# Four raw weight buffers and an earlier spreading of the decay products; the outcome's projection as three fp32r products

### What does this kernel compute?

```python
def layer(x, ...):                      # x: 8 sequences x 512 tokens x 256, fp32
    xn = layernorm(x)                   # over the 256 features, no gain
    return x + attention(xn) + ffn(xn)

def attention(x):                       # H = 16 heads of DK = 16
    q, k, v = (x @ W.T split in heads for W in (Wq, Wk, Wv))
    k = k / max(norm(k), 1e-12);  k_bar = mean(k, features)
    rho = (1 - sigmoid(W_lambda*k_bar + b_lambda)) * sigmoid(W_gamma*k_bar + b_gamma)
    for t in tokens:                    # per sequence and head
        S = rho_t * S + (1 - rho_t) * outer(v_t, k_t)
        y_t = q_t @ S
    return y @ Wo.T                     # the "projection of the outcome"

def ffn(x):                             # 1024 hidden, 8 experts, top 2
    comb = top-2 softmax weights of x @ router_w.T + router_b, summing to 1
    f(w1, b1, w2, b2) = gelu(x @ w1.T + b1) @ w2.T + b2
    return f(shared weights) + sum over e of comb[:, e] * f(weights of expert e)
```

### What does the change do?

Pieces that VectorE splits are loaded to four buffers, in the space of `mem` that the gates of attention use until `rho_ready`, so SyncE issues the first four loads after that signal, and each later load when the piece four before it is split. Two `hl` buffers stay. The pieces are dealt as 4, 2, 4, 2, 2 and ten times 3 over units 0 to 14. The 16 spreading DMAs go from SyncE (units 4 to 11) to GpSimd's queue, ahead of its loop and as soon as the rows are stored. The clearing is cut into 8 DMAs, issued in units 5 to 12. `Wo` and the outcome are cut into halves: ScalarE writes the high half, VectorE the low one, and `project` is six fp32r matmuls per tile in place of two fp32 ones. The diff, cut to its core:

```diff
-SPLITS = (3, 1, 3, 2, 1, 4) + (3,) * (NS - 6)
+SPLITS = (4, 2, 4, 2, 2) + (3,) * (NS - 6)
+AHEAD = 4
...
-        yT = sb("yT", [P, KD, P])
+        yT_hi, yT_lo = (sb(n, [P, KD, P], F32R) for n in ("yT_hi", "yT_lo"))
+        wo_hi, wo_lo = (sb(n, [P, KD, D], F32R) for n in ("wo_hi", "wo_lo"))
...
+        wo_raw = yb[0][:, :, :]
+        raw_later = [mem[:, m * PW:(m + 1) * PW] for m in range(AHEAD)]
...
             def load_piece(n):                      # SyncE
                 if n < PIECES * (NE + 1):
-                    wait(sp, w_split, n - 1)
-                    sp.dma_start(raw_part(n), piece_of(n)).then_inc(later_in[n % 2], 16)
...
-            load_piece(SPLIT)
-            load_piece(SPLIT + 1)
+                    wait(sp, w_split, max(SPLIT, n - AHEAD + 1))
+                    sp.dma_start(by_half(n, raw_later[n % AHEAD]), piece_of(n)).then_inc(later_in[n % AHEAD], 16)
+
+            sp.wait_ge(rho_ready, 2)
+            for n in range(SPLIT, SPLIT + AHEAD):
+                load_piece(n)
...
-                    load_piece(n + 2)
+                    load_piece(n + AHEAD)
                     n += 1
-                if i == 4:
-                    sp.wait_ge(rows_stored, 32)
-                if 4 <= i < 12:
-                    for a, h in heads[2 * (i - 4):2 * (i - 3)]:
-                        sp.dma_start(to_head[h][:, :, R_P + a * P:R_P + (a + 1) * P],
-                                     of_head[a * HH + h].unsqueeze(1).broadcast_to([NT, DK, P])).then_inc(
-                            prod_spread, 16)
-                if i == 12:
-                    sp.dma_start(out_tiles[:, :, :], zeros[:, 0, :].unsqueeze(1).broadcast_to([P, NT, D])).then_inc(
+                if 5 <= i < 5 + B:
+                    own = slice(NC * (i - 5), NC * (i - 4))
+                    sp.dma_start(out_tiles[:, own, :], zeros[:, 0, :].unsqueeze(1).broadcast_to([P, NC, D])).then_inc(
                         out_cleared, 16)
...
             pool.wait_ge(kp_cleared, 2)             # GpSimd
+            pool.wait_ge(rows_stored, 32)
+            for a in range(KD):
+                for h in range(HH):
+                    pool.dma_start(to_head[h][:, :, R_P + a * P:R_P + (a + 1) * P],
+                                   of_head[a * HH + h].unsqueeze(1).broadcast_to([NT, DK, P])).then_inc(prod_spread, 16)
...
                 if t == 0:                          # ScalarE, load_tile
                     act.wait_ge(rho_ready, 2)
+                    act.wait_ge(w_split, PIECES * (NE + 1))
...
             def project(t):                         # TensorE
-                pe.wait_ge(yT_ready, t + 1)
-                for k in range(KD):
-                    last = pe.matmul(ps_y[:, D:2 * D], yT[:, k, :], wo_sb[:, k, :], start=(k == 0), stop=(k == KD - 1))
-                last.then_inc(out_ps, 1)
+                pe.wait_ge(yT_lo_ready, t + 1)
+                split_product(ps_y[:, D:2 * D], [((yT_hi[:, k, :], yT_lo[:, k, :]), (wo_hi[:, k, :], wo_lo[:, k, :]))
+                                                 for k in range(KD)]).then_inc(out_ps, 1)
...
+            def outcome_low(t):                     # VectorE, first thing in the unit after the tile's
+                dve.wait_ge(yT_ready, t + 1)
+                if t == 0:
+                    dve.wait_ge(wo_lo_ready, 1)
+                wait(dve, out_ps, t)
+                dve.tensor_tensor(yT_lo[:, :, :], ps_y[:, 0:D].rearrange("p (k t) -> p k t", k=KD),
+                                  yT_hi[:, :, :].bitcast(F32), ALU.subtract).then_inc(yT_lo_ready, 1)
...
-                if i < NS:
+                if i < len(SPLITS):
                     for n in range(SPLIT + sum(SPLITS[:i]), SPLIT + sum(SPLITS[:i + 1])):
                         split(n)
```

More of the change, by code:

```diff
@@ L115, in layer_kernel @@
         idrep = sb("idrep", [P, UH * P])
-        wo_sb = sb("wo_sb", [P, KD, D])
         lg = sb("lg", [P, NT, NE])
@@ L211, in layer_kernel @@
         raw_in, w_stored = sems("raw_in0", "raw_in1"), sems("w_stored0", "w_stored1")
-        later_in, later_stored = sems("later_in0", "later_in1"), sems("later_stored0", "later_stored1")
+        later_in, later_stored = [sem(f"later_in{m}") for m in range(AHEAD)], sems("later_stored0", "later_stored1")
         w_cast, w_split, b1_in, b2_in = sems("w_cast", "w_split", "b1_in", "b2_in")
@@ L226, in layer_kernel @@
             "kp_ready", "qs_ready", "vp_ready", "y_ps", "kvst_ps", "stmp_done", "S_half", "S_ready")
-        yT_ready, out_ps, res_done = sems("yT_ready", "out_ps", "res_done")
+        yT_ready, yT_lo_ready, out_ps, res_done = sems("yT_ready", "yT_lo_ready", "out_ps", "res_done")
+        wo_hi_ready, wo_lo_ready = sems("wo_hi_ready", "wo_lo_ready")
         summed = sem("summed")
@@ L244, in piece_of, with by_half @@
             return w_all[e, :, q * PW:(q + 1) * PW]
[L246 to L249, removed]
+        def by_half(n, to):
+            return to.rearrange("p (k f) -> p k f", k=KD) if n % PIECES < PIECES // 2 else to
         def tile_of(i):
@@ L266, in _ @@
                     sp.dma_start(rows_bc[:, :], row.broadcast_to([P, R_ALL])).then_inc(small_in, 16)
-                    sp.dma_start(wo_sb[:, :, :], wo).then_inc(small_in, 16)
+                    sp.dma_start(wo_raw, wo).then_inc(small_in, 16)
                     sp.dma_start(b1f[:, :], b1[0]).then_inc(small_in, 16)
@@ L294, in load_piece @@
                 if n < PIECES * (NE + 1):
-                    wait(sp, w_split, n - 1)
-                    sp.dma_start(raw_part(n), piece_of(n)).then_inc(later_in[n % 2], 16)
-            of_head = prod_d.rearrange("(n k) t -> k n t", k=H)
-            to_head = rec_d.rearrange("n (h r) w -> h n r w", r=DK)
-            heads = [(a, h) for a in range(KD) for h in range(HH)]
-            load_piece(SPLIT)
-            load_piece(SPLIT + 1)
+                    wait(sp, w_split, max(SPLIT, n - AHEAD + 1))
[3 more added lines that the diff above has]
+                load_piece(n)
             n = SPLIT
@@ L368, in load_raw @@
                     wait(pool, w_split, n - 1)
-                    pool.dma_start(raw_part(n), piece_of(n)).then_inc(raw_in[n % 2], 16)
+                    pool.dma_start(by_half(n, raw[n % 2][:, :]), piece_of(n)).then_inc(raw_in[n % 2], 16)
             def split(n):
@@ L423, in add_sequence @@
                 pool.wait_ge(res_done, NC * (b + 1))
-                pool.wait_ge(out_cleared, 16)
+                pool.wait_ge(out_cleared, 16 * B)
                 wait(pool, added, 32 * (A0 + NC * (b + 1) - NS))
@@ L443, in _ @@
             pool.wait_ge(kp_cleared, 2)
+            of_head = prod_d.rearrange("(n k) t -> k n t", k=H)
+            to_head = rec_d.rearrange("n (h r) w -> h n r w", r=DK)
+            pool.wait_ge(rows_stored, 32)
[3 more added lines that the diff above has]
+                                   of_head[a * HH + h].unsqueeze(1).broadcast_to([NT, DK, P])).then_inc(prod_spread, 16)
             tile = 0
@@ L604, in outcome_out @@
                 wait(act, out_ps, t)
-                act.activation(yT[:, :, :], ps_y[:, 0:D].rearrange("p (k t) -> p k t", k=KD), ACT.Copy)\
+                act.activation(yT_hi[:, :, :], ps_y[:, 0:D].rearrange("p (k t) -> p k t", k=KD), ACT.Copy)\
                     .then_inc(yT_ready, 1)
@@ L628, in _ @@
                 if i == 0:
+                    act.activation(wo_hi[:, :, :], wo_raw, ACT.Copy).then_inc(wo_hi_ready, 1)
                     act.wait_ge(z_ready, 2)
@@ L772, in outcome @@
                 wait(pe, res_done, t)
-                pe.wait_ge(yT_ready, t) if t else None
+                wait(pe, yT_lo_ready, t)
                 if c:
@@ L1056, in output @@
                 if k == 0:
-                    dve.wait_ge(out_cleared, 16)
+                    dve.wait_ge(out_cleared, 16 * B)
                     for m in range(MC):
                         dve.wait_ge(meta_in[m], 16)
+                if k == 0:
+                    dve.wait_ge(wo_lo_ready, 1)
                 wait(dve, added, 32 * (k - 1))
@@ L1070, in split @@
                     dve.wait_ge(w_split, SPLIT)
-                dve.wait_ge(later_in[n % 2], 16 * ((n - SPLIT) // 2 + 1))
+                of = raw_later[n % AHEAD]
+                dve.wait_ge(later_in[n % AHEAD], 16 * ((n - SPLIT) // AHEAD + 1))
                 if n < SPLIT + 2:
@@ L1075, in split @@
                     dve.wait_ge(later_stored[n % 2], 16 * ((n - SPLIT) // 2))
-                dve.tensor_copy(hl[n % 2][:, 0:PW], raw[n % 2][:, :]).then_inc(w_cast, 1)
+                dve.tensor_copy(hl[n % 2][:, 0:PW], of).then_inc(w_cast, 1)
                 dve.wait_ge(w_cast, n + 1)
-                dve.tensor_tensor(hl[n % 2][:, PW:2 * PW], raw[n % 2][:, :], hl[n % 2][:, 0:PW].bitcast(F32),
-                                  ALU.subtract).then_inc(w_split, 1)
+                dve.tensor_tensor(hl[n % 2][:, PW:2 * PW], of, hl[n % 2][:, 0:PW].bitcast(F32), ALU.subtract)\
+                    .then_inc(w_split, 1)
```

(13 more changed lines are left out.)

### What does the profiler show before the change?

The page is one execution under the profiler, slowest core; times in us unless marked ns, Lnnn a source line. Parts: engine busy times, 40 slices in busy tenths (PEclk is TensorE's granted clock), DMA queues, the critical chain, the costliest instruction groups (busy, mean ns, idle before and its releaser), DMA issues.

```text
span 1023.9 us, 20806 instructions
## 1 busy us (share of the span) xinstructions
PE 889.7 (87%) x8228; PEld 849.7 (83%) x8228; DVE 662.3 (65%) x1010; ACT 445.2 (43%) x878; POOL 473.3 (46%) x427
## 2 busy tenths in 40 slices
PE   2878869965578875799999999999999999999995
PEld 2778769955577875699999999999999999999995
DVE  6544367832253526487988988978789788883331
ACT  4666555522223332254454444544544445444451
POOL 5365560077750010134564654745547556464433
PEclk9989979987788897799999999999999999999998
DMA  9998975576777697656877876676686665663420
GB/s 318 151 359 331 384 261 178 167 152 130 125 170 197 189 318 283 229 161 207 264 200 241 224 235 182 186 251 185 187 267 210 224 187 142 163 198 97 62 31 1
DMA packets 105680, 206.00 MB, mean 201 GB/s; under 512 B 23840, under 2 KB 69424, under 8 KB 101488
## 3 DMA queue, kind: packets, MB, share of 16 engines
q1 hardware_dynamic: 64176, 104.33, 34.6%
q0 software_dynamic: 26688, 40.81, 18.7%
q10 hardware_dynamic: 14720, 59.52, 15.8%
HBM read 132.37 MB, written 78.26 MB: 206 GB/s over the span
## 4 chain that ended last, share of the span: by engine, by line
PE 78%; DMA 8%; issue 7%; DVE 3%; ACT 2%; ACTq 0%; SPq 0%; POOLq 0%; POOL 0%; DVEq 0%
PE ps_low L643 13%; PE ps_low L645 12%; PE ps_low L644 12%; PE ps_o L747 10%; PE ps_o L748 10%; PE ps_o L749 10%; DMA b1f<-b 4%; PE ps_y L786 3%; PE ps_y L756 2%; DMA rec_d<-mem 2%; PE ps_x L703 2%; PE ps_s L794 1%; PE ps_y L778 1%; DMA rec<-wkvq 1%; DMA xg<-xs 1%
## 5 line engine op out<-in xcount | busy, mean ns | idle before, releaser
L643 PE MATMUL ps_low<-xT_hi,wf 128*128 128x256 f32 x880 | 260.4, 296 | 80.9 <-issue 59.0
L582 ACT ACTIVATE g_sb<-ps_low,b1f 128x256 f32<-128x256 f32 x440 | 183.0, 472 | 263.3 <-PE ps_low L645 250.8
L434 POOL DMA_INDIRECT out<-yb,meta_all x78 | 144.3, 1850 | 249.8 <-DVE yb L1064 172.7
L645 PE MATMUL ps_low<-xT_hi,wf 128*128 128x256 f32 x880 | 254.5, 289 | 0.0
L644 PE MATMUL ps_low<-xT_lo,wf 128*128 128x256 f32 x880 | 254.2, 289 | 0.0
L747 PE MATMUL ps_o<-wf,g_hi 128*128 128x256 f32 x880 | 252.9, 287 | 0.8 <-DVE yb L1061 0.8
L748 PE MATMUL ps_o<-wf,g_hi 128*128 128x256 f32 x880 | 247.5, 281 | 0.0
L643 PEld LDWEIGHTS ps_low<-xT_hi,wf 128*128 128x128 f32 x880 | 175.3, 199 | 86.9 <-issue 63.9
L749 PE MATMUL ps_o<-wf,g_lo 128*128 128x256 f32 x880 | 247.4, 281 | 0.0
L644 PEld LDWEIGHTS ps_low<-xT_lo,wf 128*128 128x128 f32 x880 | 175.2, 199 | 0.0
L645 PEld LDWEIGHTS ps_low<-xT_hi,wf 128*128 128x128 f32 x880 | 174.3, 198 | 0.0
(11 more groups left out here) (172 smaller groups left out, 1318.3 us busy)
## 6 DMA issues: line engine op xcount, KB each, us to landing
mem<-decay_d ACTq DMA_DIRECT2D x32, 1024.0 KB, 5.5
wf<-wsp SPq DMA_DIRECT2D x64, 512.0 KB, 5.7
wsp<-hl SPq DMA_DIRECT2D x44, 512.0 KB, 6.9
rec<-rec_d ACTq DMA_DIRECT2D x32, 640.0 KB, 7.3
rec_d<-mem SPq DMA_DIRECT2D x8, 2048.0 KB, 9.4
raw<-w_all SPq DMA_DIRECT2D x44, 256.0 KB, 7.4
wsp<-hl POOLq DMA_DIRECT2D x20, 512.0 KB, 6.0
raw<-w_all POOLq DMA_DIRECT2D x28, 256.0 KB, 7.2
```

What stands on the lines that cost most here:

```text
L434: pool.indirect_dma_start(out[:, :], id_of(k, h), yb[k % 2][:, h, :], None, bounds_check=TOK - 1, oob_is_err=False, compute_op=ALU.add)\
L582: act.activation(g_sb[:, j, :], low[:, j // 2, (j % 2) * U:(j % 2 + 1) * U], ACT.Gelu_apprx_tanh, bias=b1f[:, j:j + 1]).then_inc(gelu_done, 1)
L643: pe.matmul(dst, lh, rh, start=(k == 0), stop=False)
L645: last = pe.matmul(dst, ll, rh, start=False, stop=(k == n - 1))
```

### How fast was the old version?

| what | value |
|---|---|
| median of 3 runs | 1030.76 us |
| the profiled execution, its time / its span | 1025.81 us / 1023.9 us |
| mean granted TensorE clock | 0.946 |
| TensorE matmul busy | 889.7 us, 87% of the span |
| VectorE / ScalarE / GpSimd busy | 662.3 / 445.2 / 473.3 us |
| VectorE idle before the cast `hl<-raw` (44 of them), ended by the load of `raw` | 121.8 us |
| `raw<-w_all` from SyncE, issue to landing, median | 7.4 us |
| `wsp<-hl` from SyncE, issue to landing, median | 6.9 us |
| DMA share of the 16 engines, 206 to 284 us | 0.74 |

### Faster or slower?

Faster: a run takes 3.5% less time than it did.

The changed kernel takes 993.24 us (median of 10 runs, 990.04 to 999.48) against 1030.25 us (10 runs); the ratio is 0.9648, 95% interval 0.9613 to 0.9683, so about 36 us faster. The profiled execution took 1000.15 us (span 998.2 us), a little more than the slowest of the ten, against 1025.81 us (span 1023.9 us) before: the two traces differ by 26 us where the medians differ by 37 us.

A forecast was written before the change was run, and what follows sets the result against it. TensorE waits for VectorE in the shared stage and is itself the bound in attention. The terms -29 - 15 + 8 - 5 = -41 us gave 990 us, range 968 to 1012 us.

The forecast's parts named there:

- Units 8 to 14 fall from 16.1 to 12 us each, -29 us: Shared stage, 283.74 to 396.66 us: load leaves VectorE's wait, spreading leaves SyncE's queue; seven units at about 12 us, -29 us.
- From 206 to 284 us the scatters stay and keep half of the idle time, -15 us: Shared stage: GpSimd's scatters still crowd the DMA engines, so only 15 of TensorE's 36 idle us are gained.
- The later start of the loads and four pieces over two store buffers cost 8 us: Start, units 0 and 2: loads wait for the gates' end, four pieces share two store buffers; partly hidden, +8 us.
- The projection gives 5 us and VectorE's extra subtraction hides: Attention stage, 32 tiles: 0.88 us instead of 1.03 us each, -5 us; the subtraction falls where VectorE waits for ScalarE.
- The way to the other side, about 1039 us, with a store wait in full and late gathers: Store wait replaces load wait in full, burst delays scatters and first gathers: about 1039 us; chance 0.04 of over 0.5% slower.

### Why the prediction came near, and where its reasons failed

The forecast was 990 us within 968 to 1012 us, and the kernel takes 993.24 us. The main cause of the gain is that the 16 DMAs that spread the decay products no longer go out two in each of eight units, but in one burst. With them put back on SyncE, two in each of units 4 to 11, and all else changed, the kernel took 1019.26 us (ratio to before 0.9876 against 0.9648), so this part is worth 23 of the 36 us on top of the others. On GpSimd but still two at a time, among the scatters of sorted rows, the kernel took 1017.60 us (0.9837); in one burst on GpSimd behind the scatters, 998.74 us (0.9689). Two at a time they cost 36 to 38 us between unit 5 and unit 15, whichever engine issued them; one burst costs about 19 us, in unit 2 or in unit 11. In the traces VectorE waits for its stores in both cases.

This part needs the others: made alone in the kernel before the change, it gave 9 us (1021.32 us, 0.9913). And why two at a time cost more is open. Company with the scatters is one reason that the trace suggests (133 GB/s moved there with the pairs among them), but not the only one: with the pairs on SyncE, 22 of the 36 us were lost in units 8 to 14 (107.1 against 84.7 us), nearly all of it after the last scatter.

Point by point:

- *Units 8 to 14 fall from 16.1 to 12 us each, -29 us, because the load leaves the wait and the spreading leaves SyncE's queue.* The size was right: 12.1 us each, -28 us. Both parts of the reason show up in it: with the spreading back on SyncE these units take 107.1 us instead of 84.7 us, and with two raw buffers 90.3 us, together 28 us. Whether it is SyncE's queue that counts, or only that the spreading is gone from these units, no run tells. For the whole stretch the queue is not the cause: between the starts of unit 5 and unit 15 the kernel takes 185.5 us with the spreading on SyncE and 187.1 us with it on GpSimd two at a time, against 149.1 us with the early burst. Over the whole kernel loading four ahead instead of two is worth 9 to 10 us (1006.31 us with two).
- *From 206 to 284 us the scatters stay and keep half of the idle time, -15 us.* Units 5 to 7 gave 14 us (78.2 to 64.4 us). The share of one half was a guess that came out; the gain is the spreading's, as with it back on SyncE these units take 78.4 us again. They are still dear, 21.5 us each: the DMA engines have a busy share of 1.01 there at 150 GB/s.
- *The later start of the loads and four pieces over two store buffers cost 8 us.* This is the step that failed. The later start costs 5 us, but unit 2 takes 31.9 us instead of 10.5 us, so start and units 2 to 4 together lose 28 us in the trace. The 4 MB of spreading are issued from 173 to 183 us, a store then lands after 10.0 us in the median, and all four pieces of unit 2 wait for stores, 22.4 us in all. I had the burst only in the sentence on the other side, as a threat to the scatters, and not as a load on the unit in which it runs. With the spreading elsewhere unit 2 takes 12.6 to 12.8 us, which puts 19 us on the burst.
- *Left out of the sum: the hand-over to the experts.* With no pieces in unit 15 SyncE reaches the loads of the first expert's weights 1.2 us before VectorE begins that unit's low halves of the hidden layer instead of 12.4 us after, and TensorE's wait for these weights falls from 13.9 us to 0.6 us, part of it passing to the wait for the bias loaded behind them (2.5 to 7.8 us). The stretch from unit 15 to the first expert output takes 44.0 us instead of 51.3 us. With the old dealing of pieces alone put back, three of them in unit 15, the kernel took 1008.82 us (0.9767), 12 us more, and this stretch 53.8 us: the second largest part of the gain, and the prediction did not see it.
- *The projection gives 5 us and VectorE's extra subtraction hides.* Over 31 outputs the kernel gained 4.3 us (488.5 to 484.2 us); with the projection alone undone it took 1001.31 us (0.9695), 5 us more, though the intervals overlap. The Trainium skill ("FP8 and Floating Point Precision", TensorE Precision Notes) says that true FP32 takes four passes through the array. The trace roughly agrees: a tile's two plain products took 1.03 us, where eight fp32r starts 0.12 us apart and the last one's 0.28 us would make an estimated 1.12 us, and six of them 0.88 us.
- *The way to the other side, about 1039 us, with a store wait in full and late gathers.* The store wait came (94.6 us of VectorE's idle time), but units 10 to 14 take only 9.5 to 12.1 us with it; the first scatter starts at 231 us instead of 205 us, as unit 2 is late, and still no wait of TensorE between 382 and 427 us ends with a gather.

The near hit is thus partly luck. The loss of the first units was 20 us larger than forecast; against it stand 7 us at the hand-over that were not counted, and 11 us by which the traces (26 us apart) show less gain than the medians (37 us apart), whose place no trace shows. Two things stay open. Undone one at a time, the five parts (spreading, dealing, raw buffers, projection, clearing) cost 23, 12, 10, 5 and 4 us, 54 us in all, where together they give 36 us. Of the 18 us between them 5 us are the later start, which no run undid; the other 13 us are about what the spreading gives more as the last part (23 us) than as the only one (9 us), but that the parts interact so was not shown apart from the width of the intervals. And the single clearing DMA, at 1000.85 us (0.9687), can't be told from the split one.

### What carries over to other kernels?

Ask of a background transfer not only which queue it is in but how it is dealt out: here two DMAs in each of eight units cost about twice what all 16 cost in one burst. A burst is paid for where it lands, here about 19 us in unit 2 as in unit 11; whether a unit with less background work of its own would pay less was not tried. Look at what stands last in the queue before the next stage's first load: with no pieces in the last unit the hand-over was 9.8 us shorter, for no work saved. And try a part both ways, alone in the old kernel and undone in the new one: the spreading was worth 9 us the one way and 23 us the other.

### What did the runs show of the hardware that was not expected?

The DMA engines' busy share says little about the rate. In the changed kernel the share is 1.01 at 150 GB/s while the scatters of 8-byte rows run, and in the kernel with one clearing DMA it is 1.01 at 351 GB/s in the stretch of the clearing. The kernel with the spreading behind the scatters has scatters without spreading from 230 to 275 us: 0.97 busy at 146 GB/s. The windows of the last two, DMA share and GB/s last:

```profile
352.00:374.00 22.00, 16.77 (x141) 16.60 (x140) 8.63 (x13) 7.39 (x13) 4.48 (x4) 0.95 1.01 351
```

```profile
230.00:275.00 45.00, 28.23 (x200) 27.89 (x200) 15.31 (x23) 11.48 (x22) 34.33 (x36) 0.80 0.97 146
```

The Trainium skill ("DMA: Bandwidth & Descriptors", Specifications) says that a transfer needs at least 512 B for line rate, below which the engine reads, modifies and writes. The traces agree with the direction: where the scatters run, 1,975 of 7,075 packets are under 512 B at 150 GB/s, and in the clearing 210 of 5,595 at 351 GB/s. No run here took the scatters away, so their share in the low rate is argued from these stretches and not shown alone.

The same 16 spreading DMAs leave different records by queue: with them on GpSimd the kernels count 98,624 packets, and with them on SyncE 105,793, at the same 206.00 MB. The time did not follow the count (1017.60 against 1019.26 us where both went out two at a time).
